# Local attention layers: half-width query and key stages, Newton rounds between other work, weight tiles loaded one per step

### What is the reference?

```python
def attn_layer(x, Wqkv, qs, ksc, Wo):          # x: 1024 tokens x 128
    q, k, v = jnp.split(x @ Wqkv, 3, -1)       # 16 heads of 64
    q = l2norm(q) * qs
    k = l2norm(k) * ksc
    q = q * cos * scale + rotate_half(q) * sin * scale
    k = k * cos * inv + rotate_half(k) * sin * inv
    out = local_attention(q, k, v)             # windows of 32 tokens, each sees itself and the one before
    return out @ Wo

def ffn_layer(x, g, bln, W1, b1, W2, b2):      # layer norm, gated GELU, two products
    ...
for i in range(6):
    x = attn_layer(shift_tokens(x), Wqkv[i], q_scale[i], k_scale[i], Wo[i]) + x
    x = ffn_layer(shift_tokens(x), ln_g[i], ln_b[i], W1[i], b1[i], W2[i], b2[i]) + x
```

### What does the change do?

Keys and queries are projected, rotated and squared one PSUM bank (512 columns) at a time, with a semaphore count for each half. The squares follow the rotation for queries too, and the rotation of the queries no longer waits for the squares. The Newton iteration for the norms is cut into a guess and three rounds that VectorE takes between the maxima and before the key rotation. SyncE loads each weight tile once its last user in the layer is through, in several steps. On TensorE the output transposes stand between the two halves of the scores, and the output projection between the two halves of the value product.

```diff
             def step(at):                                   # SyncE
+                swapped(at(2))
+                refill(at(2), ((qk_ps, 4, 4),), ("wk",))
+                refill(at(3), ((qk_ps, 4, 4),), ("wq",))
+                refill(at(4), ((v_ps, 1, 1),), ("wv",))
+                refill(at(6), ((wo_ps, 1, 1),), ("wo",))
+                refill(at(LAST_STAGE), ((ff_ps, 1, 1), (y_ps, 1, 1)), ("w1", "w2"))
                 even_windows(at(2))
-                u = at(LAST_STAGE)
-                if u is not None and u.place == UPS - 1 and u.layer + 2 < DEPTH:
-                    after(sp, y_ps, u.n)
-                    own_wait(sp, passed)
-                    weights.load(sp, u.layer + 2)
...
             def step(at):                                   # GpSimd
                 key_tail(at(2))
                 inverse_deviations(at(6))
+                widen_key_scales(at(2))
                 halves_across(KEYS, at(1))
                 tokens(at(0))
-                widen_key_scales(at(2))
                 halves_across(QUERIES, at(1))
...
                 scores(at(3), 0)                            # TensorE
                 ln_var(at(6))
+                if at(5) is not None:
+                    vacated(pe, ((sq_ready, at(2), 4, 4), (oT_ready, at(6), 1, 1)))
+                    outputs_across(at(5))
                 scores(at(3), 1)
-                if at(5) is not None:
-                    vacated(pe, ((rot, at(2), 4, 4), (oT_ready, at(6), 1, 1)))
-                    outputs_across(at(5))
...
-                    project(KEYS, at(1))
+                    project(KEYS, 0, at(1))
+                    project(KEYS, 1, at(1))
...
+                weighted(0, at(4))
                 if at(5) is not None:
                     vacated(pe, ((xa_done, at(7), 1, UNITS + 1), (xn_ready, at(6), 1, 1)))
                     out_projection(at(5))
-                weighted(at(4))
+                weighted(1, at(4))
                 if at(1) is not None:
-                    vacated(pe, ((sq_ready, at(1), 2, 1),))
-                    project(QUERIES, at(1))
+                    for half in range(2):
+                        vacated(pe, ((sq_ready, at(1), 4, half + 1),))
+                        project(QUERIES, half, at(1))
...
-            def square(i, u):                               # ScalarE
+            def square(i, half, u):
                 if u is None:
                     return
-                if i == KEYS:
-                    after(act, rot, u.n, 4, 2)
-                else:
-                    after(act, qk_ps, u.n, 2, 2)
-                after(act, norm_ps, u.n - 1)
-                nc.scalar.activation(sq[:, i, :], flat(projected), ACT.Square).then_inc(sq_ready, 1)
+                after(act, rot, u.n, 8, 4 * i + 2 * half + 2)
+                if half == 0:
+                    after(act, norm_ps, u.n - 1)
+                nc.scalar.activation(sq[:, i, 512 * half:512 * half + 512], projected[:, half, :], ACT.Square).then_inc(sq_ready, 1)
...
-                exponentials(0, (0, PAIRS), at(3))
-                square(KEYS, at(1))
+                exponentials(0, (0, 5), at(3))
+                square(KEYS, 0, at(1))
+                exponentials(0, (5, 7), at(3))
+                square(KEYS, 1, at(1))
+                exponentials(0, (7, PAIRS), at(3))
                 exponentials(1, (0, PAIRS), at(3))
-                square(QUERIES, at(1))
+                square(QUERIES, 0, at(1))
+                square(QUERIES, 1, at(1))
...
                 reciprocals(at(4))                          # VectorE
+                norms_in(at(2))
+                newton_guess(at(2))
                 maxima(0, at(3))
                 ln_normed(at(6))
+                newton_round(0, at(2))
                 maxima(1, at(3))
                 residual_ffn(at(7))
-                rotate_cos(KEYS, at(1))
-                rotate_sin(KEYS, at(1))
+                newton_round(1, at(2))
+                newton_round(2, at(2))
+                for half in range(2):
+                    rotate_cos(KEYS, half, at(1))
+                    rotate_sin(KEYS, half, at(1))
...
-                norms_in(at(2))
-                newton(at(2))
+                residual(at(5))
                 outputs(at(4))
-                residual(at(5))
-                rotate_cos(QUERIES, at(1))
-                rotate_sin(QUERIES, at(1))
+                for half in range(2):
+                    rotate_cos(QUERIES, half, at(1))
+                    rotate_sin(QUERIES, half, at(1))
```

More of the change, by code:

```diff
@@ L588, in start, with load @@
             sp.dma_start(dst, self.t[name]).then_inc(self.consts, 16)
-    def load(self, sp, layer):
+    def load(self, sp, layer, names=("wk", "wq", "wv", "wo", "w1", "w2")):
         src = lambda name: self.t[name][layer]
         b = layer % 2
[L593 to L598, removed]
+        if "wk" in names:
+            sp.dma_start(self.wqk[b][:, 1, :], src("wqk")[:, 1, :]).then_inc(self.wk_ready[b], 16)
+        if "wq" in names:
+            sp.dma_start(self.wqk[b][:, 0, :], src("wqk")[:, 0, :]).then_inc(self.wq_ready[b], 16)
+        if "wv" in names:
+            sp.dma_start(self.wv[b][:, :, :], src("wv")).then_inc(self.wv_ready[b], 16)
+        if "wo" in names:
+            sp.dma_start(self.wo[b][:, :, :], src("wo")).then_inc(self.wo_ready[b], 16)
+        if "w1" in names:
+            sp.dma_start(self.w1[b][:, :], src("w1")).then_inc(self.w1_ready[b], 16)
+        if "w2" in names:
+            sp.dma_start(self.w2[b][:, :, :], src("w2")).then_inc(self.w2_ready[b], 16)
 class TailWeights:
@@ L728, in even_windows, with refill, swapped @@
                     sp.dma_start(veven[x][high, :, :], vodd[x][low, :, :]).then_inc(veven_ready[x], 16)
-            def step(at):
-                even_windows(at(2))
-                u = at(LAST_STAGE)
-                if u is not None and u.place == UPS - 1 and u.layer + 2 < DEPTH:
-                    after(sp, y_ps, u.n)
-                    own_wait(sp, passed)
-                    weights.load(sp, u.layer + 2)
+            def refill(u, users, names):
+                if u is None or u.place < UPS - 1 or u.layer + 2 >= DEPTH:
+                    return
+                for done, per, k in users:
+                    after(sp, done, u.n, per, k)
+                own_wait(sp, passed)
+                weights.load(sp, u.layer + 2, names)
+            def swapped(u):
+                if u is not None:
+                    sp.wait_ge(swap_ready[QUERIES], SWAP * (u.n + 1))
+                    own_wait(sp, passed)
+            def step(at):
+                swapped(at(2))
[4 more added lines that the diff above has]
+                refill(at(LAST_STAGE), ((ff_ps, 1, 1), (y_ps, 1, 1)), ("w1", "w2"))
+                even_windows(at(2))
             tail.load(sp)
@@ L757, in tokens @@
                 after(pool, xa_done, u.n)
-                after(pool, qk_ps, u.n - 3, 2, 2)
+                after(pool, qk_ps, u.n - 3, 4, 4)
                 after(pool, v_ps, u.n - 3)
@@ L771, in halves_across @@
                     return
-                after(pool, rot, u.n, 4, 2 * i + 2)
+                after(pool, rot, u.n, 8, 4 * i + 4)
                 own_wait(pool, passed)
@@ L821, in _, with project @@
             pe.wait_ge(mask_ready, START + 1)
-            def project(i, u):
+            def project(i, half, u):
                 if u is None:
                     return
[L826 to L829, removed]
+                if half == 0:
+                    after(pe, hs_ready, u.n)
+                    after(pe, (wk_ready, wq_ready)[i][u.layer % 2], u.layer // 2, 16, 16)
+                for p in range(4 * half, 4 * half + 4):
+                    ins = nc.tensor.matmul(projected[:, half, (p % 4) * UNIT:(p % 4 + 1) * UNIT], wqk[u.layer % 2][:, 1 - i, p * P:(p + 1) * P],
                                            hs[u.n % 3][:, :], start=True, stop=True)
@@ L836, in norms @@
                     return
-                after(pe, sq_ready, u.n, 2, 2)
+                after(pe, sq_ready, u.n, 4, 4)
                 for i in range(4):
@@ L903, in probs_across, with weighted @@
                 ins.then_inc(probsT_ps, 1)
-            def weighted(u):
+            def weighted(half, u):
                 if u is None:
                     return
[L908 to L911, removed]
+                if half == 0:
+                    after(pe, probsT_ready, u.n)
+                    moved(pe, u.n)
+                    own_wait(pe, passed)
+                for p in range(half * PAIRS // 2, (half + 1) * PAIRS // 2):
                     for w in range(4):
@@ L918, in weighted @@
                                                    start=True, stop=True, tile_position=(hp * DH, WIN * w))
-                ins.then_inc(pv_ps, 1)
+                if half == 1:
+                    ins.then_inc(pv_ps, 1)
             def outputs_across(u):
@@ L1002, in step @@
                 if at(1) is not None:
```

(50 more changed lines are left out.)

### What did one profiled run look like?

One profiled execution on the slowest core, in us unless ns is written; L12 is line 12 of the kernel. 1 busy time (PEld: TensorE's weight loads), 2 busy tenths in 40 slices (PEclk: granted clock), 3 DMA queues, 4 the chain that ended last, 5 costly groups with the idle time before them and its releaser, 6 DMA issues. The chain is left out here.

```text
span 1170.8 us, 46149 instructions; the slowest of 8 cores (1147.2 to 1170.8 us)
## 1 busy us (share of the span) xinstructions
PE 1007.9 (86%) x19344; PEld 817.0 (70%) x19344; DVE 784.2 (67%) x1876; ACT 806.1 (69%) x2248; POOL 310.6 (27%) x415
## 2 busy tenths in 40 slices
PE   6876799899999899998999889999889989987546
PEld 4655577787878778776878677877768777866412
DVE  2855667576676587776787767786667777863563
ACT  2842668677776678876888778887678787885312
POOL 0003223232233232422332333332323323310023
PEclk8987899988888899999999999999999999998756
DMA  8214444434334534446434355434364434430000
GB/s 250 75 28 82 90 93 82 85 69 82 73 74 92 147 78 90 87 81 164 93 77 91 74 115 142 93 77 90 72 167 84 96 71 87 82 64 2 1 0 10
DMA packets 37647, 99.79 MB, mean 85 GB/s; under 512 B 9888, under 2 KB 11040, under 8 KB 37312
## 3 DMA queue, kind: packets, MB, share of 16 engines
q0 software_dynamic: 15360, 50.34, 23.5%
q1 hardware_dynamic: 22080, 46.49, 14.9%
HBM read 21.04 MB, written 0.26 MB: 18 GB/s over the span
## 5 line engine op out<-in xcount | busy, mean ns | idle before, releaser
L1070 ACT ACTIVATE loc_probs<-loc_scored,loc_ebias,loc_rnorm 128x64 f32<-128x64 f32 x768 | 300.3, 418 | 4.8 <-DVE loc_ebias L1222 4.8
L829 PE MATMUL loc_projected<-loc_hs,loc_wqk 128*128 128x128 f32 x1536 | 205.3, 290 | 29.1 <-ACT loc_sq L1051 20.1
L829 PEld LDWEIGHTS loc_projected<-loc_hs,loc_wqk 128*128 128x128 f32 x1536 | 191.0, 202 | 40.7 <-ACT loc_sq L1051 28.0
L776 POOL DMA_DIRECT2D loc_ks<-loc_msin x96 | 84.3, 1006 | 394.2 <-DVE loc_msin L1184 384.4
L1070 ACT ACTIVATION_READ_ACCUMULATOR loc_probs<-loc_scored,loc_ebias,loc_rnorm 128x1 f32 x768 | 168.1, 219 | 0.0
L776 POOL DMA_DIRECT2D loc_qr<-loc_msin x96 | 83.3, 1015 | 213.7 <-DVE loc_msin L1184 213.7
L1051 ACT ACTIVATE loc_sq<-loc_projected 128x1024 f32<-128x1024 f32 x96 | 99.8, 1039 | 58.1 <-DVE loc_msin L1184 50.1
L1184 DVE SCALAR_TENSOR_TENSOR loc_msin<-loc_projected,loc_params,loc_tab 128x1024 f32<-128x1024 f32 x96 | 122.3, 1274 | 0.0
L892 PE MATMUL loc_mixed<-loc_wv,loc_hs 128*64 128x512 f32 x384 | 96.1, 623 | 26.4 <-DVE loc_o L1238 26.4
L1175 DVE SCALAR_TENSOR_TENSOR loc_ks<-loc_projected,loc_params,loc_tab 128x1024 f32<-128x1024 f32 x48 | 61.6, 1283 | 71.3 <-PE loc_projected L829 71.3
L1096 ACT ACTIVATE loc_oT<-loc_projected 128x1024 f32<-128x1024 f32 x48 | 49.3, 1027 | 78.6 <-PE loc_projected L926 78.5
(11 more groups left out here) (265 smaller groups left out, 2002.5 us busy)
## 6 DMA issues: line engine op xcount, KB each, us to landing
loc_ks<-loc_msin POOLq DMA_DIRECT2D x96, 256.0 KB, 4.1
loc_qr<-loc_msin POOLq DMA_DIRECT2D x96, 256.0 KB
loc_veven<-loc_vodd SPq DMA_DIRECT2D x192, 64.0 KB, 3.2
loc_veven<-loc_vodd SPq DMA_DIRECT2D x96, 128.0 KB, 4.1
loc_wqk<-wqk_dram SPq DMA_DIRECT2D x12, 512.0 KB, 7.8
loc_wv<-wv_dram SPq DMA_DIRECT2D x6, 512.0 KB, 8.9
loc_wo<-wo_dram SPq DMA_DIRECT2D x6, 512.0 KB, 9.6
loc_tab<-tables_dram SPq DMA_DIRECT2D x1, 2048.0 KB, 10.7
```

The costliest lines, as they stand in the source:

```text
L776: pool.dma_start(there, msin[i][half:P:2, :], accum_op=ALU.add).then_inc(swap_ready[i], 16)
L829: ins = nc.tensor.matmul(projected[:, p // 4, (p % 4) * UNIT:(p % 4 + 1) * UNIT], wqk[u.layer % 2][:, 1 - i, p * P:(p + 1) * P], hs[u.n % ...
L1070: ins = nc.scalar.activation(probs[u.odd][:, p, hp, :], scored[:, hp, p * 2 * WIN:(p + 1) * 2 * WIN], ACT.Exp, bias=ebias[u.odd][:, k:k + ...
```

### What were the times without the change?

| | |
|---|---|
| time before, median of 3 | 1181.18 us (1178.08 to 1182.21) |
| profiled execution: time, span of its slowest core | 1172.55 us, 1170.8 us |
| busy, share of the span: PE, PEld | 86%, 70% |
| busy: ACT, DVE, POOL | 69%, 67%, 27% |
| busy share of PE, 600 to 800 us | 183.14 of 200 us at granted clock 1.00 |
| busy share of PE, 280 to 300 us | 19.64 of 20 us at granted clock 0.81 |

### What was predicted before the run?

The prediction took TensorE to bound the six local layers, idling under a tenth of a plain step through loops with VectorE and ScalarE. Sum: 1181 - 20 (refill) + 5 (plain steps) = 1166 us, range 1142 to 1195.

### What happened to the run time?

New time over old: 0.9767, so faster.

| | before | after |
|---|---|---|
| time, median of ten runs each | 1178.18 us | 1144.91 us |
| ratio, 95% interval | | 0.9767 (0.9698 to 0.9836) |
| profiled execution: time, span of its slowest core | 1172.55, 1170.8 us | 1134.12, 1132.3 us |
| busy: PE, PEld, DVE, ACT | 86%, 70%, 67%, 69% | 89%, 71%, 70%, 72% |

What follows compares the result with a forecast made beforehand.

Steps and rivals of the forecast that it cites:

- the main term of the sum: Weight refill, burst given steps of its own: 5 us back in each of four bursts, -20 us.
- The refill, "-20 us": Six weight tiles per layer, loaded in one burst before: 5 of 6.08 us excess removed four times, -20 us.
- The plain step, "+0.15 us": Full step of the local layers: grows by about 0.15 us, over about 33 steps at full clock +5 us.
- The maxima: Row maxima on VectorE: start 1.1 us later, as the output transposes stand before the second half of the scores.
- the key square: ScalarE: the first half key square starts about when the whole one did.
- the value eviction: ScalarE: ends about 0.9 us later; it frees the next hidden product's bank, which had 0.89 us to spare.
- What VectorE gained: VectorE's wait before the rotation goes, but ScalarE eats up the gain; the step grows by about 0.15 us.
- the price of the transposes: Output transposes on TensorE, 1.10 us, now before the second half of the scores: row maxima start 1.1 us later.

### Why the prediction came out as it did

The prediction had 1166 us and faster; the kernel got faster, from 1178.18 to 1144.91 us (ratio 0.9767). The direction and the rough size held, but the main term of the sum did not, and a gain that the sum left out stood in for it. That the total came out near is in part luck.

- **The refill, "-20 us": mis-sized.** The forecast put down 5 of the 6.08 us by which the step after a weight burst exceeded a plain one to the burst, and took them out four times. With the burst put back alone the kernel took 1145.45 us, no measurable loss in the medians; step by step, the 39 steps of the full pipe took 764.1 us in the median of the cores in place of 758.2. So four bursts cost about 6 us, not 20. Two things misled. The 6.08 us were core 0's; on the other seven cores the same step exceeded a plain one by 2.3 to 4.0 us. And the long steps are left over with the tiles spread out: on an undisturbed core the pair after the second layer took 20.7 and 21.2 us before, 20.8 and 21.6 us after. In them TensorE stops for up to 3 us in the middle of a group of matmuls, and the profile shows nothing that it waits for (the last section has what the record points to). That a burst stood near a long step was no proof that it made all of it.
- **The plain step, "+0.15 us": near, and as good as nothing.** It went from 18.91 to 18.97 us on core 0 and to 18.82 to 18.87 us on core 5, so the forecast +5 us for it did not come. The maxima do start 1.0 us later behind the hidden product, and VectorE's wait for the scores there grew from 0.55 to 1.05 us; the key square does come about as before, 11.1 us behind the hidden product; the value eviction does use up its spare time, down from 0.89 to some 0.24 us. What VectorE gained went, as forecast, into a loop that is as long as the old one.
- **What the sum left out: the filling of the pipe.** I counted full steps only. In the first eight steps, where TensorE has less to do and waits for the chain projection, rotation, square, projection, half widths count at once: 133.9 to 122.1 us on an undisturbed core, 11.8 us, the largest single piece of the gain found in the traces. With whole widths put back these steps took 139.4 to 143.7 us, with the Newton operations put back behind the key rotation 126.8 to 132.7 us. The other 39 steps gave 9.6 us, scattered over long ones; TensorE's stops without a visible wait fell from 27.3 to 17.5 us there. The refill has a part in it: over all cores, stops of more than 0.4 us came to 22.6 us before and 16.7 us after in the median, and to 21.5 us with the burst put back alone.
- **The clock.** Before, some cores went through a layer at a mean granted clock of 0.81, with steps of 21.1 us in place of 18.9; in the profiled execution after, none did. Cores 0 to 3 had it together, cores 6 and 7 together three layers later, cores 4 and 5 not at all. Other runs of the change had cores at a mean of 0.93. This adds 10 to 20 us to the slowest core of a run. A mean clock under 0.944 was seen on 24 of 96 cores in the executions of the change and on 57 of 112 in fourteen executions of the kernel before; but the stretches come to groups of cores together and the executions were on several chips, so whether the change makes them rarer was not settled. The Trainium skill, TensorE: Matmul & The Clock Gate, Seeing it yourself, tells of a current limit that holds a whole die at 13/16 of the clock (81.2%); the level agrees with 0.81, but cores 6 and 7 had it while 4 and 5 of the same die were at 0.99 to 1.00 (720 to 820 us of the profiled execution before).

The main cause of the outcome: half widths and the new place of the Newton operations shorten the loop from the scores through VectorE and ScalarE back to TensorE, and the change gives part of what it saves back by putting the output transposes into that loop. With whole widths put back (and the squares in their old places in ScalarE's list) the kernel took 1192.22 us, 47 us more than the change; with the Newton operations put back behind the key rotation 1212.74 us, 68 us more. With the rest in place, each of the two carries the kernel from slower than before to faster. Against that, the output transposes stand in the very loop: with these alone put back behind the scores the kernel took 1121.12 us (ratio 0.9517), 24 us less than the change, and the plain step 18.2 to 18.4 us. About half of the 24 us is the clock's, which stayed up in those executions: on cores with a mean granted clock of 0.944 or more the kernel before has a median span of 1148 us, the change 1126.1 us, and the change without its transposes in the loop 1113.5 us. By these the change gains 22 us, where without its transposes in the loop it would gain 35. The prices of widths and Newton place were measured with the transposes in the loop and do not add up with the rest; without the transposes they may be smaller, which was not tried.

The forecast saw the price of the transposes, but as one term of a step that comes out even. It did not ask what the step would be without it: 0.6 us less.

Parting the value product around the output projection gave nothing: in one piece the kernel took 1141.75 us, with the same plain step of 18.9 us. It does cost TensorE work: the value product 2 x 0.86 us in place of 1.48 us, the output projection 2.05 us in place of 1.95 us. The Trainium skill, TensorEngine Tiling (Array Packing), Key Properties, says that a change of tiling mode drains TensorE; the traces agree, at about 0.1 us more per passage between whole-array and tiled matmuls (they show the price, not the drain itself). Half widths cost the other engines too: two squares of 606 ns in place of one of 1,039 ns. The Trainium skill, Advanced Engine Details and Errata, The Read-Write Bubble, names a latency paid between instructions and advises large tiles of 512 or 1024 elements; the 0.17 us here agree with the cost, the halves of 512 columns stay within the advice, and the 47 us show that a shorter chain can be worth far more.

### What carries over to other kernels?

When every engine has a gap in each step and none is full, look for the loop that closes from step to step, and price a move by whether it adds to that loop: 1.07 us of transposes cost 0.6 us a plain step more on the loop than off it. Small dependent operations belong where their engine already waits for another. Count the filling of a pipe as a part of its own, since there the chain's length counts in full, and don't put the excess of a long step down to its neighbour in time without taking the neighbour away, and look at every core before taking one core's excess for the price.

### What did the runs show of the hardware?

TensorE's busy share misleads here: it rose from 183.14 to 192.40 of 200 us (600 to 800 us, core 0) while the step stayed at 18.9 us. That is some 0.9 us more a step, of which the value product in two parts (0.24 us) and the longer output projection (0.1 us) are named above: passages between tile shapes count as work. And TensorE stops inside groups of matmuls with nothing shown that it waits for, ten times in the 39 steps of core 5 of the change; one such stop:

```profile
506.18 0.79 PE L891 MATMUL loc_scored<-loc_kr,loc_qr 64*32 64x64 f32 x56
509.54 0.32 PE L891 MATMUL loc_scored<-loc_kr,loc_qr 64*32 64x64 f32 x8 [2.56 <-issue]
```

Fifty-six of 64 matmuls of one group ran, and the last eight came 2.56 us later, with no wait between them in the program. The DMA records of the same trace point to the cause. A packet of 16 KB on the queue that the profile calls `instruction` landed at 508.03 us, 1.51 us before the last eight began, and the one before it had started 10.8 us earlier. All 76 stops of more than 0.4 us in the 39 steps of the change's eight cores ended 1.2 to 1.7 us after such a packet landed, and so did all 91 with the transposes alone put back. So TensorE seems to have run out of instructions there. With the weights in one burst these stops came to 21.5 us a core in place of 16.7, with the transposes alone put back to 22.8, which is how a shorter plain step lost part of its gain. What makes a packet late was not tried.
